# A piecewise-linear GELU feed-forward: from float rounding constants to int32 fixed point, with the work shared out anew between the engines

### What is the reference?

```python
h = h + _L1_attn_ref(_layernorm(h), ...)
x = _layernorm(h)                       # (8, 257, 256): 256 rows and one class row of each of 8 images
def float2fix(x, bits):                 # bits = 8
    return jnp.round(x * 2.0**bits) / 2.0**bits
_PWL_X = jnp.linspace(-4.0, 4.0, 33)    # knots 0.25 apart
_PWL_Y = 0.5 * _PWL_X * (1.0 + erf(_PWL_X / sqrt(2.0)))
def pwlin_gelu_basic(x):
    xq = float2fix(x)
    y = jnp.interp(xq, _PWL_X, _PWL_Y)
    y = jnp.where(xq > 4.0, xq, jnp.where(xq < -4.0, 0.0, y))
    return float2fix(y)
u = float2fix(x @ w1 + b1)              # w1: 256 x 1024
u = float2fix(pwlin_gelu_basic(u))
out = float2fix(u @ w2 + b2)            # w2: 1024 x 256
h = h + out
```

### What does the change do?

Values between the two products are held as int32 multiples of 1/256. ScalarE reads the up-product from PSUM, scales it by 256, adds the bias and writes int32 (`round_in`), and it turns the interpolated int32 back to float (`to_float`). VectorE takes knot and fraction by two bit masks, makes the rise, and multiplies and adds in two fused operations, the last of which writes int32. GpSimd has no work in the chunk loop beyond two small operations per pair for the normalisation. The result of a pair is scaled, biased and rounded in one operation per image, and added to the rows in another. The results lie in two alternating sets of PSUM banks, two row tiles to a bank. The class rows become chunk 20 of 33, in line with the others, where they were the last one. In the diff, the lines taken out of the engines' programs are left out, as they stand in the listing above.

```diff
@@ constants and setup @@
-ROUND = 49152.0
+FIX = 256.0
+KNOT = 64
...
-                        nc.vector.tensor_copy(b1q[:, :], kvbank[:, 1, 0:KF]).then_inc(f["b1"], 1)
+                        nc.vector.tensor_scalar(b1q[:, :], kvbank[:, 1, 0:KF], FIX, None, ALU.mult).then_inc(f["b1"], 1)
...
-        hq = [sb(f"hq_{i}", [P, W], scope=scope) for i in range(SLOT)]
-        knot = [sb(f"knot_{i}", [P, W], scope=scope) for i in range(SLOT)]
+        hq = [sb(f"hq_{i}", [P, W], I32, scope=scope) for i in range(SLOT)]
+        knot = [sb(f"knot_{i}", [P, W], I32, scope=scope) for i in range(SLOT)]
+        frac = [sb(f"frac_{i}", [P, W], I32, scope=scope) for i in range(SLOT)]
         gl = [sb(f"gl_{i}", [P, W], scope=scope) for i in range(SLOT)]
         gr = [sb(f"gr_{i}", [P, W], scope=scope) for i in range(SLOT)]
-        frac = [sb(f"frac_{i}", [P, W], scope=scope) for i in range(SLOT)]
+        yi = [sb(f"yi_{i}", [P, W], I32, scope=scope) for i in range(SLOT)]
         yt = [sb(f"yt_{i}", [P, KF, W], scope=scope) for i in range(2)]
         ytc = sb("ytc", [P, KF, B], scope=scope)
-        z = [sb(f"z_{i}", [P, TPB, D], scope=scope) for i in range(2)]
-        zc = sb("zc", [B, D], scope=scope)
+        zi = [sb(f"zi_{i}", [P, TPB, D], I32, scope=scope) for i in range(2)]
+        zci = sb("zci", [B, D], I32, scope=scope)
         s = f
+        CLS_AT = 20
+        LAG = 5
         N_CHUNK = NP * KF + 1
-        CLS_AT = 3
-        LAG = 6
-        def chunk_cols(c):
-            return slice(0, W) if c < NP * KF else slice(0, KF * B)
+        def pair_at(c):
+            return divmod(c - (c > CLS_AT), KF)
+        def place(p, m):
+            n = KF * p + m
+            return n + (n >= CLS_AT)
+        def is_cls(c):
+            return c == CLS_AT
+        def cols(c):
+            return slice(0, KF * B if is_cls(c) else W)
+        def rounded(c):
+            return c + 1 - (c >= CLS_AT)
+        def z_banks(p, i):
+            return bank[2 + 2 * (p % 2) + i]
         with nc.Block() as block:
             @block.sync
             def _(sp):
                 for p in range(NP):
+                    if p == NP - 1:
+                        sp.wait_ge(s["hc_out"], 1)
+                        sp.dma_start(out[:, 0, :], hcls[:, :]).then_inc(out_stored, 16)
                     for i in range(2):
-                        sp.wait_ge(s["h_out"], 2 * p + i + 1)
                         b = 2 * p + i
+                        sp.wait_ge(s["h_out"], b + 1)
                         sp.dma_start(out[b, 1:POS, :].rearrange("(t p) d -> p t d", p=P), hrow[:, TPB * b:TPB * b + TPB, :]).then_inc(out_stored, 16)
-                sp.wait_ge(s["h_out"], B + 1)
-                sp.dma_start(out[:, 0, :], hcls[:, :]).then_inc(out_stored, 16)
                 sp.wait_ge(out_stored, 16 * (B + 1))
             @block.gpsimd
             def _(pool):
...
+                pool.wait_ge(s["w_in"], 32)
+                nc.gpsimd.tensor_scalar(b2q[:, :], b2q[:, :], FIX, None, ALU.mult).then_inc(s["b2"], 1)
+                for p in range(2, NP):
+                    deviations3(pool, p)
             @block.vector
             def _(dve):
...
+                def round_cls(c):
+                    dve.wait_ge(s["h_ps"], c + 1)
+                    dve.wait_ge(s["b1"], 1)
+                    nc.vector.scalar_tensor_tensor(hq[c % SLOT][:, 0:KF * B].rearrange("p (m b) -> p m b", b=B),
+                                                   kvbank[:, c % 2, 0:KF * B].rearrange("p (m b) -> p m b", b=B), FIX,
+                                                   rep(b1q[:, :], 2, B), ALU.mult, ALU.add).then_inc(s["hqc"], 1)
+                def knots(c):
+                    i, n = c % SLOT, cols(c)
+                    if is_cls(c):
+                        dve.wait_ge(s["hqc"], 1)
                     else:
...
+                        dve.wait_ge(s["hq"], rounded(c))
                     if c >= SLOT:
                         dve.wait_ge(s["gl"], 2 * (c + 1 - SLOT))
...
+                    nc.vector.tensor_scalar(knot[i][:, n], hq[i][:, n], -KNOT, None, ALU.bitwise_and).then_inc(s["knot"], 1)
+                def fraction(c):
+                    i, n = c % SLOT, cols(c)
+                    nc.vector.tensor_scalar(frac[i][:, n], hq[i][:, n], KNOT - 1, None, ALU.bitwise_and).then_inc(s["frac"], 1)
+                def rise(c):
+                    i, n = c % SLOT, cols(c)
+                    dve.wait_ge(s["gl"], 2 * c + 2)
+                    nc.vector.tensor_tensor(gr[i][:, n], gr[i][:, n], gl[i][:, n], ALU.subtract).then_inc(s["rise"], 1)
+                def climb(c):
+                    i, n = c % SLOT, cols(c)
+                    dve.wait_ge(s["rise"], c + 1)
                     dve.wait_ge(s["frac"], c + 1)
...
+                    nc.vector.scalar_tensor_tensor(gr[i][:, n], frac[i][:, n], FIX / KNOT, gr[i][:, n], ALU.mult, ALU.mult).then_inc(s["climb"], 1)
                 def interpolate(c):
...
+                    i, n = c % SLOT, cols(c)
+                    dve.wait_ge(s["climb"], c + 1)
+                    if c >= SLOT:
+                        dve.wait_ge(s["y"], c + 1 - SLOT)
+                    nc.vector.scalar_tensor_tensor(yi[i][:, n], gl[i][:, n], FIX, gr[i][:, n], ALU.mult, ALU.add).then_inc(s["yi"], 1)
                 def take_down(p):
                     for i in range(2):
                         n = 2 * p + i
                         dve.wait_ge(s["z_ps"], n + 1)
...
+                        if n == 0:
+                            dve.wait_ge(s["b2"], 1)
+                        nc.vector.scalar_tensor_tensor(zi[i][:, :, :], z_banks(p, i)[:, :].rearrange("p (t d) -> p t d", t=TPB), FIX,
+                                                       rep(b2q[:, :], 1, TPB), ALU.mult, ALU.add).then_inc(s["z"], 1)
                 def store(p, i):
                     at = TPB * (2 * p + i)
...
+                    dve.wait_ge(s["z"], 2 * p + i + 1)
+                    nc.vector.scalar_tensor_tensor(hrow[:, at:at + TPB, :], zi[i][:, :, :], 1.0 / FIX, hrow[:, at:at + TPB, :],
+                                                   ALU.mult, ALU.add).then_inc(s["h_out"], 1)
+                def take_cls():
+                    dve.wait_ge(s["zc_ps"], 1)
+                    nc.vector.scalar_tensor_tensor(zci[:, :], bank[1][0:B, 0:D], FIX, b2q[0:B, :], ALU.mult, ALU.add).then_inc(s["zc"], 1)
+                def store_cls():
+                    dve.wait_ge(s["zc"], 1)
+                    nc.vector.scalar_tensor_tensor(hcls[:, :], zci[:, :], 1.0 / FIX, hcls[:, :], ALU.mult, ALU.add).then_inc(s["hc_out"], 1)
+                for c in range(N_CHUNK + 1):
                     if c < N_CHUNK:
...
+                        if is_cls(c):
+                            round_cls(c)
+                        knots(c)
+                    if c:
+                        rise(c - 1)
                     if c < N_CHUNK:
...
+                        fraction(c)
+                    if c:
+                        climb(c - 1)
+                    for p in range(NP):
+                        if c == place(p, 1) and p + 1 < NP:
                             rows_low3(dve, p + 1)
...
+                        if c == place(p, 2) and p + 2 < NP:
                             statistics3(dve, p + 2)
...
+                        if c == place(p, 5) and p + 2 < NP:
                             normalise3(dve, p + 2)
+                        if c == place(p, KF - 1) + LAG:
+                            take_down(p)
+                        if c == place(p, KF - 1) + LAG + 1:
+                            store(p, 0)
+                            store(p, 1)
+                    if c == CLS_AT + LAG + 1:
+                        take_cls()
+                    if c == CLS_AT + LAG + 2:
+                        store_cls()
+                    if c:
+                        interpolate(c - 1)
                 take_down(NP - 1)
                 for i in range(2):
                     store(NP - 1, i)
...
             @block.scalar
             def _(act):
...
+                act.wait_ge(s["b1"], 1)
+                def round_in(c):
+                    i = c % SLOT
+                    act.wait_ge(s["h_ps"], c + 1)
+                    if c >= SLOT:
+                        act.wait_ge(s["frac"], c + 1 - SLOT)
+                    m = pair_at(c)[1]
+                    nc.scalar.activation(hq[i][:, :], kvbank[:, c % 2, :], ACT.Identity, bias=b1q[:, m:m + 1], scale=FIX).then_inc(s["hq"], 1)
+                def knot_values(c):
+                    i, n = c % SLOT, cols(c)
                     act.wait_ge(s["knot"], c + 1)
                     if c >= SLOT:
...
+                        act.wait_ge(s["yi"], c + 1 - SLOT)
+                    nc.scalar.activation(gl[i][:, n], knot[i][:, n], ACT.Gelu, scale=1.0 / FIX).then_inc(s["gl"], 1)
+                    nc.scalar.activation(gr[i][:, n], knot[i][:, n], ACT.Gelu, bias=shift[:, 0:1], scale=1.0 / FIX).then_inc(s["gl"], 1)
```

(153 more changed lines are left out.)

19 lines of the change are left out of this document (removed).

### What does the profiler show before the change?

One profiled execution on the slowest core, in us unless ns is written; L12 is line 12 of the kernel. 1 busy time (PEld: TensorE's weight loads), 2 busy tenths in 40 slices (PEclk: granted clock), 3 DMA queues, 4 the chain that ended last, 5 costly groups with the idle time before them and its releaser, 6 DMA issues. The chain is left out here.

```text
span 899.3 us, 11721 instructions
## 1 busy us (share of the span) xinstructions
PE 683.8 (76%) x3858; PEld 549.4 (61%) x3858; DVE 545.0 (61%) x1328; ACT 247.8 (28%) x574; POOL 343.5 (38%) x282
## 2 busy tenths in 40 slices
PE   1155789997730599998917899999999769779786
PEld 0013566665430498888915688888888667657664
DVE  5975465654140244565632856555654747999998
ACT  0000011111210254444502334334434413323221
POOL 1023334434135045544645032202220426767673
PEclk9996799998655699999957999999999959999899
DMA  8006400000002943455321000000000000000001
GB/s 283 0 0 211 171 0 1 0 0 0 1 12 82 258 132 123 134 179 175 112 62 53 0 2 1 1 0 0 0 0 0 1 1 1 1 12 12 23 1 47
DMA packets 34212, 47.09 MB, mean 52 GB/s; under 512 B 4087, under 2 KB 27471, under 8 KB 34049
## 3 DMA queue, kind: packets, MB, share of 16 engines
q1 hardware_dynamic: 32576, 42.44, 14.7%
q0 software_dynamic: 1600, 4.21, 1.5%
HBM read 35.02 MB, written 9.50 MB: 50 GB/s over the span
## 5 line engine op out<-in xcount | busy, mean ns | idle before, releaser
L2047 PE MATMUL bank<-w,yt 128*128 128x256 f32 x256 | 64.0, 397 | 14.0 <-DVE z L1955 8.7
L1891 POOL TENSOR_TENSOR frac<-hq,knot 128x512 f32<-128x512 f32 (+1 forms) x33 | 52.5, 1592 | 54.5 <-DVE knot L1922 54.5
L1451 POOL TENSOR_TENSOR osb<-vcls,prob 128x512 f32<-128x512 f32 x16 | 16.6, 1060 | 130.7 <-ACT prob L1666 130.7
L2047 PEld LDWEIGHTS bank<-w,yt 128*128 128x128 f32 x256 | 50.3, 200 | 25.0 <-DVE z L1955 10.0
L222 POOL TENSOR_TENSOR w1l<-w,w1h 128x2048 fp32r<-128x2048 f32 x7 | 32.6, 4657 | 86.1 <-ACT w1h L219 86.1
L1492 DVE CUSTOM_DVE_ANT_0 sx<-bank,toeplitz 128x129 f32<-128x129 f32 (+1 forms) x128 | 40.5, 354 | 37.2 <-PE bank L1728 35.5
L1666 ACT ACTIVATE prob<-sx,low 128x129 f32<-128x129 f32 (+1 forms) x128 | 57.0, 451 | 16.2 <-DVE low L1492 16.2
L227 PE MATMUL bank<-w2h,htl 128*108 128x256 f32 x192 | 54.3, 283 | 0.0
L229 PE MATMUL bank<-w2h,hth 128*108 128x256 f32 x192 | 53.8, 280 | 0.0
L228 PE MATMUL bank<-w2l,hth 128*108 128x256 f32 x192 | 53.8, 280 | 0.0
L1728 PE MATMUL bank<-qk 64*128 64x129 f32 (+1 forms) x256 | 51.7, 350 | 0.0
(11 more groups left out here) (394 smaller groups left out, 2001.6 us busy)
## 6 DMA issues: line engine op xcount, KB each, us to landing
w<-in_L_ffn_W SPq DMA_DIRECT2D x16, 1024.0 KB, 9.1
xe<-expert_in SPq DMA_DIRECT2D x8, 324.0 KB
expert_in<-zrow SPq DMA_DIRECT2D x10, 256.0 KB
xrow<-in_x SPq DMA_DIRECT2D x2, 1024.0 KB, 7.6
xrow<-hrow SPq DMA_DIRECT2D x4, 512.0 KB
w<-in_L_ffn_w SPq DMA_DIRECT2D x2, 1024.0 KB, 7.8
out<-xrow SPq DMA_DIRECT2D x8, 256.0 KB
expert_out<-ys SPq DMA_DIRECT2D x8, 216.0 KB
```

The source lines that it names most:

```text
L1891: nc.gpsimd.tensor_tensor(frac[i][:, n], hq[i][:, n], knot[i][:, n], ALU.subtract).then_inc(s["frac"], 1)
L2047: ins = nc.tensor.matmul(bank[2 + t][:, 0:D], yt[p % 2][:, m, P * t:P * t + P], w2[:, m, :], start=(m == 0), stop=(m == KF - 1))
```

### What were the times without the change?

| quantity | before |
|---|---|
| median of 3 runs | 895.49 us (894.92 to 902.24) |
| span of the profiled execution, first to last instruction | 899.3 us |
| TensorE matmul busy | 683.8 us (76%) |
| VectorE busy | 545.0 us (61%) |
| GpSimd busy | 343.5 us (38%) |
| ScalarE busy | 247.8 us (28%) |
| mean granted TensorE clock | 0.897 |

### What was expected?

VectorE was taken to bound the last stage, with TensorE a near equal afterwards. 33 x 3.5 = 115 us, plus 2 and 9, ends it at 870 instead of 899: 895.5 - 29 = 866.5, say 867 us, range 857 to 881.

### What happened to the run time?

The kernel now needs 3.8% less time.

The changed kernel takes 864.02 us (median of four runs, 862.96 to 867.33). The kernel before, with a fourth run added to the three listed above, has a median of 898.61 us (894.92 to 902.24). The ratio is 0.9623, 95% interval 0.9587 to 0.9658. The forecast was 867 us in a range of 857 to 881, with 895.5 us as the time before.

What follows compares the result with a forecast made beforehand.

Steps and rivals of the forecast that it cites:

- VectorE bounds the stage before: Last stage, some 155 us from 744 to 899.3 us: VectorE bounds it, busy 19.97 of 20 us against ScalarE's 6.67.
- Part of its time is contention with GpSimd: VectorE in the last stage: the product takes 1.75 us with GpSimd at work, a comparable pass without it 0.68.
- ScalarE takes two passes more and is still third: ScalarE in the chunk loop: from two to four passes, 2.5 to 2.9 us a chunk, about 90 us, still third.
- TensorE becomes a near equal, at 3.04 us a chunk and about 110 us: TensorE in the last stage: 98 us for chunks, about 110 with class row, transposes and the pipe's end.
- The low end of the range, 857 us for TensorE alone: Whole kernel: if TensorE alone sets the last stage's pace without idle time, about 857 us.
- Two engines near 105 to 110 us do not fully overlap, so 3.5 us a chunk: Chunk loop, handed between three engines: VectorE and TensorE won't overlap fully, so 33 x 3.5 = 115 us.
- VectorE's 105 us: VectorE in the last stage: about 2.5 us a chunk plus about 20 us of other work, some 105 us.
- The sum, 744 + 115 + 2 + 9 = 870 us: Stage's end: 744 start, 115 loop, 2 start-up, 9 from VectorE's last pass to the last store landing; 870 instead of 899.
- The double banks take away TensorE's wait for the result to be read: Down-products in the last stage: double result banks remove TensorE's wait for the result to be read; no size given.
- A reload of the GELU table would make it slower: ScalarE: rounding displaces GELU's table, two 1.28 us reloads a chunk, 85 us, ending near 925; unlikely, slower by over 1% 0.03.

### Why was the prediction right?

The main cause of the gain: VectorE set the pace of the last stage, and the change took two loads off it at once, the lengthening of its passes while GpSimd worked beside it and the two rounding passes of each chunk. Its work in the stage fell from 148.4 to 103.3 us, and TensorE's own work became the limit. The stage went from 153.5 to 123.4 us, the whole from 898.61 to 864.02 us.

- **VectorE bounds the stage before.** Right: it was busy 19.97 us in a window of 20. Even two more passes a chunk on VectorE (43.6 us of them), put there only to take GpSimd out of the loop of the kernel before, did not make that kernel slower: 892.26 us, ratio 0.9933 (0.9905 to 0.9962). Other passes became shorter by about as much: the product of fraction and rise fell from 1.25 to 0.68 us, the last rounding from 0.67 to 0.41, and the addition of a result to its rows from 1.40 to 0.69.
- **Part of its time is contention with GpSimd.** Right, and the prediction understated how much hangs on it. With two GpSimd subtractions a chunk put beside the changed kernel, on tiles that nobody reads, it took 906.85 us, 1.0098 of the kernel before: the whole gain was gone. In that form the second bit mask takes 1.07 us in place of 0.42 and the product 1.29 in place of 0.69, 1.25 us a chunk for these two.
- **ScalarE takes two passes more and is still third.** Right: it was busy 80 us in the stage, where about 90 were forecast. With both roundings put back on VectorE and GpSimd still out, the kernel took 887.80 us and the stage 143.9 us, so this move is worth 20.5 of the 30.1 us. Of the other 9.6, the kernel before won 3.4 when GpSimd's passes went to VectorE and little else was changed. The last 6.2 belong to masks for subtractions, fused roundings, double result banks and the class rows' earlier place, and were not taken apart; of the last the trace shows that before, the addition of the class rows ended 1.8 us behind that of the last image. The ratios of whole times split the gain in much the same way: 2.6% of the kernel before for the roundings, 0.7% for GpSimd, 0.5% for the rest. In another order the shares can be others: with GpSimd kept busy the stage is 162.9 us even with the roundings on ScalarE. One version was not run: the roundings on ScalarE with GpSimd still making its two subtractions, which would leave VectorE three passes a chunk. So it is not shown that both moves were needed.
- **TensorE becomes a near equal, at 3.04 us a chunk and about 110 us.** Right as to the engine, but it became the limit and not an equal. Without the fraction's mask and the multiplication by it (27 us less of VectorE's work, the interpolated values then not those of the reference) the kernel took 867.55 us and the stage 123.0 us, in effect no less than the changed kernel. The term was a little small: TensorE is busy 112.3 us from 744 us on, part of that at a granted clock of 0.50. The low end of the range, 857 us for TensorE alone, does not follow from this term: 744 + 110, less the 3.8 us between profile and time, gives 850.
- **Two engines near 105 to 110 us do not fully overlap, so 3.5 us a chunk.** The loop of 33 x 3.5 = 115 us came out at 115.3 us, from the first rounding at 742.07 us to the end of the last interpolation at 857.37. That is partly luck, because the 3.5 us was assumed and its reason was not the one that held (VectorE's 105 us, for its part, measured 103.3). Chunks ran at 3.1 us, TensorE's own pace. What lay above that was the filling of the loop, in which TensorE waited 4.3 us, and the class rows: their 48 products of 8 columns took 6.8 us, and the granted clock stood at 0.50, 1.2 GHz, from about 806 to 812 us. The sum, 744 + 115 + 2 + 9 = 870 us, lies 4.5 us above the profile's 865.5. Of these, 3.9 are a stage that began earlier than 746 us, which no run traces to the change, and the rest is a shorter end, 8.1 us for 9.
- **The double banks take away TensorE's wait for the result to be read.** Right, but the prediction gave it no price. With one set of banks the changed kernel took 875.27 us, and the stage was 8.2 us longer: two waits of 6.4 us together, now on the engine that sets the pace, and slower products behind the longer one.
- **A reload of the GELU table would make it slower.** It did not happen: the stage of the changed kernel has one table load of 1.28 us, and no gap between rounding and GELU after it. The Trainium skill, ScalarE: Activation LUTs, section "Table sets: the hidden batching unit", says that identity and copy stand in every set; this trace agrees.

### What carries over to other kernels?

GpSimd's help with elementwise passes is to be judged by what it does to VectorE: here two GpSimd passes a chunk cost VectorE slightly more time than doing them on VectorE (148.4 against 146.1 us busy in the stage). When VectorE is full and ScalarE is not, ScalarE's scale, bias and conversion can take rounding passes off it: reading the up-product into int32 took 0.68 us there against 0.74 on VectorE, and the way back to float 0.63 against 0.42. Work out the next engine's floor before the gain is forecast, and after the change go on there: a down-product in fp32r alone (860.32 us) and spreading the narrow products alone (861.78 us) could not be told from the changed kernel (864.02 us), while both together took 854.55 us.

### What did the runs show of the hardware that was not expected?

- A run of 48 products with 8 columns each kept TensorE of the changed kernel busy 2.00 of 2 us in every window, and yet the granted clock fell from 1.00 to 0.50 in it or right at its end, in each of the eight profiles that have the run (the two kernels and six variants). With the same products six at a time between wide ones it stayed at 1.00 there. The busy time of the profile did not tell the two apart.
- A 256-column product in plain fp32 takes two instructions of 0.19 us (eight in 1.54 us); as a low and a high fp32r product it takes two of 0.12 us from start to start.
- One GpSimd instruction of 4.60 us at the start of the stage, the split of weights for the fp32r product, held a VectorE bit mask that met it to 4.27 us in place of 0.42.
- int32 operands or results change nothing on VectorE: a fused two-operand pass of 128 x 512 takes 0.685 us with int32 on one side and 0.68 with floats; a pass with constants takes 0.415 us from int32 to float and 0.414 from float to float.
